# Distance matmuls of a graph layer in pairs, as 32-row tiles of the array

## The chip, the cores and the metric

The kernel runs on one core of a Trainium2 chip. The metric is the device time of one launch in microseconds (us). The engines are named as in the profile: PE is TensorE (PEld its weight loads), DVE is VectorE, ACT is ScalarE, POOL is GpSimd, SP issues the DMAs.

## The reference

Two layers on x (16 batches of 1024 nodes, 256 features). Layer 0 works on the first 25 nodes alone and takes the first 5% of the time. Layer 1, where the change lies, is per batch (h is the normalised, rectified x; conv, gates and the rest are cut):

```python
s = x @ w_se.T + b_se                       # three columns per node
sq = jnp.sum(s * s, axis=-1)
dist = sq[:, :, None] + sq[:, None, :] - 2.0 * jnp.einsum('bnd,bmd->bnm', s, s)
A = jnp.exp(-dist) * mask                   # mask is adj
msg = jax.nn.relu(x @ w_msg.T + b_msg)
x_nmp = jnp.einsum('bnm,bmd->bnd', A, msg)
```

## The kernel before

Layer 1 goes through the 16 batches in a software pipeline. The first and the last batch are written out, the other 14 are a loop of two batches per turn. Each engine has one program in a fixed order, and semaphores tie the programs together.

On PE a batch is, in this order: a 1x1 convolution (L1268), the messages (L1324), the transposed result of the batch before (L1293), the products of a 17-tap convolution (L1413), and the four gates (L1268). The convolution has two halves, m = 0 and m = 1, of 80 steps each, and a step is three matmuls of 256 or 257 columns. Other work is let in between steps by a table, `between`: the stacks (L1336) at step 16 of m = 0, the distance matmuls (`distances`, L1346), and the matmuls that pass the messages on (`passing`, L1361).

The matrix A of a batch is made in 16 pieces of 128 x 512. Piece j goes through five places: `distances(j)` on PE writes it into PSUM bank 6 (j even) or 7 (j odd); `exponential(j)` on ACT (L879) turns it into E[j % 2]; `weigh(j)` on DVE (L1094) multiplies E by adj; `high(j)` on ACT (L886) rounds it to a_hi; POOL subtracts (L821) to give a_lo. `exponential(j)` has to wait for the subtraction of piece j - 2, whose half of E it overwrites, and `distances(j)` has to wait for `exponential(j - 2)`, whose bank it overwrites. On ACT the order is exponential(1), high(0), exponential(2), high(1), and so on.

The contraction of a distance matmul has 24 rows: three embedding columns and a squared length, split into bf16 parts and combined in six pairs (`PAIRS`). DVE writes them into RS and LS (L1085, L1086), PE transposes these (L1336), ACT copies them into RT and LT (L873), and L1346 multiplies all 128 partitions of LT and RT, of which those past 24 hold zeros. On DVE these copies stand ahead of the two `split_sum` (L1015 to L1031), and those ahead of `weigh(0)`:

```python
split_sum(0)
split_sum(1)
for j in range(PIECES):
    weigh(j)
    if j == 2:
        even_part(0)
    if j == 3:
        odd_part(0)
    if j == 4 and not last:
        norm_stats(b + 1)
```

`even_part` and `odd_part` read convolution products and so wait for PE.

Of the kernel before, what the change touches and what calls it, by code (L numbers as in the profile page):

```python
# [22 lines left out]
ALU = mybir.AluOpType  # L23
# [3 lines left out]
P = 128  # L27
HALF = 512
# [17 lines left out]
def wait(engine, sem, value):  # L46

    if isinstance(value, int) and value <= 0:
        return
    engine.wait_ge(sem, value)  # L50


def build(nc, x, adj_t, adj_head, l0_w1, l0_w2, l0_b1, l0_b2, fusion_w, masks, ones_row, eye_d, weights, cols_d, row_d, out):
# [4 lines left out]
    T = N // P  # L58
# [6 lines left out]
    ADJ_RING = 4  # L65
    ROWS = NODES + 3
    MW = D + 3

    OFF_CONV1 = 0
    OFF_MSG = OFF_CONV1 + C * D  # L70
    OFF_IH = OFF_MSG + C * MW
    OFF_HH = OFF_IH + 2 * C * 3 * D
# [14 lines left out]
    with ExitStack() as ctx:  # L87
        def sem(name):
            return ctx.enter_context(nc.semaphore(name))

        def keep(name, shape, dt):
            return ctx.enter_context(nc.sbuf_tensor(name, shape, dt))
# [10 lines left out]
        gate_b = keep("gate_b", [P, 6], F32)  # L103
        row_b = keep("row_b", [P, MW], F32)
        half_neg = keep("half_neg", [P, 4 * NG], F32)
        ps = ctx.enter_context(nc.psum_tensor("ps", [P, 8, HALF], F32))
# [56 lines left out]
        with ExitStack() as l0:  # L163
            def sb(name, shape, dt=F32):
                return l0.enter_context(nc.sbuf_tensor(name, shape, dt))
# [424 lines left out]
        parts = [sb(f"part{i}", [P, T, 4], BF16) for i in range(3)]  # L590
        ssq = sb("ssq", [P, T, 3])
        nsq = sb("nsq", [P, T])
        RS = sb("RS", [P, T, P], BF16)
        LS = sb("LS", [P, T, P], BF16)
        RT = sb("RT", [P, N], BF16)
        LT = sb("LT", [P, N], BF16)
# [39 lines left out]
        pe_dist = sem("pe_dist")  # L636
# [12 lines left out]
        act_exp = sem("act_exp")  # L649
# [49 lines left out]
        BANK_DIST = (6, 7)  # L699
# [3 lines left out]
        PIECES = H * T  # L703
# [39 lines left out]
        def first(b):  # L743
            return isinstance(b, int) and b == 0
# [209 lines left out]
        def _(dve):  # L954
# [43 lines left out]
            def body(b, p, q, last):  # L998
# [34 lines left out]
                def message(t):  # L1033

                    bank = BANK_MSG[t % 4]
                    dve.wait_ge(pe_msg, T * b + t + 1)
                    nc.vector.scalar_tensor_tensor(emb[:, t, 0:3], ps[:, bank, D:MW], 1.0 / WSCALE, row_b[:, D:MW],
                                                   ALU.mult, ALU.add)
# [23 lines left out]
                n = 0  # L1062
# [17 lines left out]

                wait(dve, pe_stack, 2 * b)
                for k, (left, right) in enumerate(PAIRS):
                    if first(b) and left == 0:
                        nc.vector.memset(LS[:, :, 4 * k + 3:4 * k + 4], -1.0)
                    nc.vector.tensor_copy(RS[:, :, 4 * k:4 * k + 4], parts[right][:])  # L1085
                    ins = nc.vector.tensor_scalar(LS[:, :, 4 * k:4 * k + 3], parts[left][:, :, 0:3], 2.0, None, ALU.mult)  # L1086
                ins.then_inc(stack_done, 1)

                def weigh(j):
# [160 lines left out]
            hidden(0, 0, 0)  # L1250
            hidden(0, 0, 1)
            batches(dve, body)
            add_rows(B - 1, range(4))

        @block.tensor
        def _(pe):
            out_ins = [None, None]

            def weight(off, k, width, lo, n):

                at = off + k * width + lo
                return w_hi[:, at:at + n], w_lo[:, at:at + n]
# [34 lines left out]
            def body(b, p, q, last):  # L1297
# [19 lines left out]
                for t in range(T):  # L1317
                    if t >= 4:
                        pe.wait_ge(msg_f, T * b + t - 3)
                    for k in range(C):  # L1320
                        wh, wl = weight(OFF_MSG, k, MW, 0, MW)
                        cut = slice(t * P, (t + 1) * P)
                        for n, (v, w) in enumerate(((h_hi, wh), (h_hi, wl), (h_lo, wh))):
                            ins = nc.tensor.matmul(ps[:, BANK_MSG[t % 4], 0:MW], v[:, p, k, cut], w,  # L1324
                                                   start=(k == 0 and n == 0), stop=(k == C - 1 and n == 2))
# [10 lines left out]
                            ins = nc.tensor.transpose(ps[:, BANK_STACK[i], :].bitcast(BF16)[:, t * P:(t + 1) * P], src[:, t], eye_b[:])  # L1336
                        ins.then_inc(pe_stack, 1)

                def distances(j):

                    h, t = divmod(j, T)
                    if j == 0:
                        pe.wait_ge(act_stack, 2 * (b + 1))
                    if j >= 2:
                        pe.wait_ge(act_exp, PIECES * b + j - 1)
                    nc.tensor.matmul(ps[:, BANK_DIST[j % 2], :], LT[:, t * P:(t + 1) * P], RT[:, h * HALF:(h + 1) * HALF],  # L1346
                                     start=True, stop=True).then_inc(pe_dist, 1)

                def passing(j):

                    h, t = divmod(j, T)
                    if j == 0:
                        pe.wait_ge(pool_mlo, T * (b + 1))
                        wait(pe, out_done, 4 * b)
                    if j == T:
                        pe.wait_ge(c2_step, summed(b, 1, 6))
                    pe.wait_ge(pool_alo, PIECES * b + j + 1)
                    for d in range(C):
                        cut = slice(d * P, (d + 1) * P)
                        for n, (w, v) in enumerate(((m_hi, a_hi), (m_hi, a_lo), (m_lo, a_hi))):  # L1360
                            ins = nc.tensor.matmul(ps[:, BANK_NMP[h][d], :], w[:, t, cut], v[:, t],  # L1361
                                                   start=(t == 0 and n == 0), stop=(t == T - 1 and n == 2))
                    ins.then_inc(pe_piece, 1)


                between = {(0, 16): [stacks]}
                for t in range(T):
                    between.setdefault((0, 22 + 7 * t), []).append(lambda t=t: distances(t))
                    between.setdefault((1, 3 + 9 * t), []).append(lambda t=t: passing(t))
                    between.setdefault((1, 4 + 9 * t), []).append(lambda t=t: distances(T + t))  # L1370

                def place_free(m, name):

# [22 lines left out]
                for m in range(C):  # L1396
                    step = 0
                    for name, k in ORDER:
# [12 lines left out]
                        for a, col in enumerate(taps):  # L1411
                            for i, (w, v) in enumerate(((w_hi, seq_hi), (w_hi, seq_lo), (w_lo, seq_hi))):
                                ins = nc.tensor.matmul(ps[:, bank, at:at + width], w[:, col:col + P], v[:, k, s, a:a + width],  # L1413
                                                       start=(k == 0 and a == 0 and i == 0),
                                                       stop=(k == C - 1 and a == len(taps) - 1 and i == 2))
# [22 lines left out]
                def operand(off, k, hi, lo):  # L1438
# [5 lines left out]
                           lambda h, k=k: n_lo[h][:, k * HALF:(k + 1) * HALF]) for k in range(C)]  # L1444
# [27 lines left out]
            transposed(0, 0)  # L1472
            transposed(0, 1)
            batches(pe, body)
            pe.wait_ge(g_cand, 4 * B)
            pe.wait_ge(act_z, 4 * B)
# [62 lines left out]
```

## Time and profile before

| | before |
|---|---|
| median of three runs | 2396.5 us (2395.95 to 2397.6) |
| span of the profiled execution, first to last instruction | 2395.5 us |
| PE busy | 2304.4 us, 96% |
| DVE busy | 1422.3 us, 59% |
| ACT busy | 874.8 us, 37% |
| POOL busy | 537.1 us, 22% |
| mean granted clock of TensorE | 0.984 of full speed |

For the profiled execution the span is the time that is known; it is 1.0 us under the median of the runs. Busy shares are means over stages. One batch takes about 140 us, or 144 us where the loop turns. Times of a stretch are counted from the start of the span; the rows below are mostly of the third batch (number 2), whose convolution begins near 410 us.

### The profile page before, as it was taken

The page shows a single profiled execution, that of the slowest core. Times are in us where ns is not written, and L with a number is a line of the kernel's source. Part 1 is how long each engine was busy: PE and PEld are TensorE (multiplying, and loading weights), DVE is VectorE, ACT ScalarE, POOL GpSimd, SP SyncE. Part 2 cuts the span into 40 slices and gives each one's busy share as a digit, 9 for nine tenths or more (in the row PEclk, how much of TensorE's full clock was granted, in tenths as well). Part 3 has the DMA queues.
Part 4 walks back from the last instruction along what each step waited for, and adds up shares of the span by engine and source line. Part 5 has one row for each costly group of instructions (what it writes and reads, how often), then busy time and mean ns, then how long its engine had stood idle before and what let it go on. Part 6 is the DMA issues. An engine that isn't in the chain of part 4 may idle for free.

```text
span 2395.5 us, 41551 instructions
## 1 busy us (share of the span) xinstructions
PE 2304.4 (96%) x15188; PEld 1505.2 (63%) x15188; DVE 1422.3 (59%) x3077; ACT 874.8 (37%) x1538; POOL 537.1 (22%) x481
## 2 busy tenths in 40 slices
PE   6599999999999999999999999999999999999998
PEld 5475665747566485765747566574756647576673
DVE  6874664638467374745637465563846637474653
ACT  4342433324243332433334243332424333243431
POOL 1031221303122131311303122130312213131220
PEclk9799999999999999999999999999999999999998
DMA  5220211202121030211202021120211103021110
GB/s 194 88 61 27 67 58 45 71 11 88 36 63 62 11 98 18 85 40 46 71 18 93 23 73 53 44 72 18 85 33 63 62 11 98 18 85 40 38 51 27
DMA packets 68824, 134.53 MB, mean 56 GB/s; under 512 B 8438, under 2 KB 12150, under 8 KB 68598
## 3 DMA queue, kind: packets, MB, share of 16 engines
q1 hardware_dynamic: 65958, 128.96, 16.9%
q8 instruction: 134, 2.20, 0.4%
q10 hardware_dynamic: 2640, 2.62, 0.3%
q14 instruction: 92, 0.75, 0.1%
HBM read 114.32 MB, written 17.24 MB: 55 GB/s over the span
## 4 chain that ended last, share of the span: by engine, by line
issue 66%; POOL 18%; PE 11%; DVE 3%; ACT 1%; DMA 1%; POOLq 0%; SPq 0%; DVEq 0%; ACTq 0%
POOL a_lo L821 11%; PE ps L1413 4%; PE ps L1268 4%; POOL m_lo L817 3%; POOL a_hi L828 3%; PE ps L1361 2%; POOL rstd L811 1%; PE ps L508 0%; DVE w_lo L374 0%; PE ps L522 0%; PE ps L1346 0%; POOLq L820 0%; DMA w_raw<-in_weights 0%; DVE w_raw L388 0%; PE ps L557 0%
## 5 line engine op out<-in xcount | busy, mean ns | idle before, releaser
L1413 PE MATMUL ps<-seq_hi,w_hi 128*128 128x256 f16 (+1 forms) x2560 | 699.2, 273 | 0.2
L1413 PE MATMUL ps<-seq_hi,w_lo 128*128 128x256 f16 (+1 forms) x2560 | 698.3, 273 | 0.0
L1413 PE MATMUL ps<-seq_lo,w_hi 128*128 128x256 f16 (+1 forms) x2560 | 698.1, 273 | 0.0
L821 POOL TENSOR_TENSOR a_lo<-E,a_hi 128x512 f16<-128x512 f32 x256 | 310.4, 1215 | 697.6 <-ACT a_hi L886 697.4
L879 ACT ACTIVATE E<-ps,nsq 128x512 f32<-128x512 f32 x256 | 176.1, 688 | 484.3 <-PE ps L1346 348.6
L1094 DVE SCALAR_TENSOR_TENSOR E<-E,adj 128x512 f32<-128x512 f32 x256 | 203.6, 805 | 226.2 <-ACT E L879 226.0
L1413 PEld LDWEIGHTS ps<-seq_lo,w_hi 128*128 128x128 f16 x2560 | 250.2, 98 | 71.6
L828 POOL TENSOR_TENSOR a_hi<-h_hi,a_lo 128x512 f32<-128x512 f16 x64 | 85.7, 1339 | 930.9 <-ACT a_lo L947 930.9
L1413 PEld LDWEIGHTS ps<-seq_hi,w_hi 128*128 128x128 f16 x2560 | 249.4, 97 | 47.3 <-issue 2.1
L1413 PEld LDWEIGHTS ps<-seq_hi,w_lo 128*128 128x128 f16 x2560 | 249.1, 97 | 32.3
L1233 DVE SCALAR_TENSOR_TENSOR a_lo<-ps,a_lo 128x512 f32<-128x512 f32 x64 | 44.3, 692 | 372.5 <-PE ps L1268 369.2
L1361 PE MATMUL ps<-a_hi,m_lo 128*128 128x512 f16 x512 | 194.0, 379 | 0.0
L1361 PE MATMUL ps<-a_lo,m_hi 128*128 128x512 f16 x512 | 194.0, 379 | 0.0
L1361 PE MATMUL ps<-a_hi,m_hi 128*128 128x512 f16 x512 | 194.0, 379 | 0.0
L886 ACT ACTIVATE a_hi<-E 128x512 f16<-128x512 f32 x256 | 159.3, 622 | 62.0 <-DVE E L1094 62.0
L1268 PE MATMUL ps<-h_hi,w_hi 128*128 128x512 f16 x512 | 152.5, 379 | 5.4 <-ACT evac L846 2.5
L1268 PE MATMUL ps<-h_hi,w_lo 128*128 128x512 f16 x512 | 152.3, 379 | 0.0
L1268 PE MATMUL ps<-h_lo,w_hi 128*128 128x512 f16 x512 | 152.3, 379 | 0.0
L1268 PE MATMUL ps<-E,w_hi 128*128 128x512 f16 x384 | 145.5, 379 | 0.0
L1230 DVE SCALAR_TENSOR_TENSOR a_lo<-tr,a_lo 128x512 f32<-128x512 f32 x64 | 44.0, 687 | 167.6 <-ACT tr L939 167.6
L817 POOL TENSOR_TENSOR m_lo<-mf,m_hi 128x256 f16<-128x256 f32 x128 | 95.6, 763 | 124.3 <-ACT m_hi L868 121.2
L943 ACT ACTIVATE a_lo<-ps,gate_b 128x512 f32<-128x512 f32 x64 | 40.5, 684 | 208.1 <-PE ps L1268 208.1
(189 smaller groups left out, 3729.4 us busy)
## 6 DMA issues: line engine op xcount, KB each, us to landing
adj<-in_adj_t SPq DMA_DIRECT2D x256, 256.0 KB, 2.7
xrow<-in_x SPq DMA_DIRECT2D x16, 512.0 KB
tr<-in_x SPq DMA_DIRECT2D x32, 256.0 KB, 2.7
out<-c2f SPq DMA_DIRECT2D x32, 256.0 KB, 2.1
out<-tr SPq DMA_DIRECT2D x32, 256.0 KB, 2.4
xrow<-in_x SPq DMA_DIRECT2D x16, 484.0 KB
c2f<-in_x SPq DMA_DIRECT2D x32, 242.0 KB
w_raw<-in_weights SPq DMA_DIRECT2D x8, 512.0 KB, 4.8
```

The source lines that it names most:

```text
L817: nc.gpsimd.tensor_tensor(m_lo[:, t], mf[:, t % 4], m_hi[:, t], ALU.subtract).then_inc(pool_mlo, 1)
L821: nc.gpsimd.tensor_tensor(a_lo[:, j % T], E[:, j % 2], a_hi[:, j % T], ALU.subtract).then_inc(pool_alo, 1)
L828: nc.gpsimd.tensor_tensor(res[:, m, h * HALF:(h + 1) * HALF], h_hi[:, p, m, h * HALF:(h + 1) * HALF], cand[:, h], ALU.subtract).then_inc(p ...
L879: nc.scalar.activation(E[:, j % 2], ps[:, BANK_DIST[j % 2], :], ACT.Exp, bias=nsq[:, j % T:j % T + 1]).then_inc(act_exp, 1)
L886: nc.scalar.activation(a_hi[:, j % T], E[:, j % 2], ACT.Copy).then_inc(act_ahi, 1)
L943: nc.scalar.activation(tz[:, h], ps[:, BANK_Z[h], :], ACT.Tanh, bias=gate_b[:, 2 + m:3 + m], scale=0.5 / WSCALE).then_inc(act_z, 1)
L1094: nc.vector.scalar_tensor_tensor(E[:, j % 2], E[:, j % 2], ASCALE, adj[:, j % ADJ_RING], ALU.mult, ALU.mult).then_inc(a_done, 1)
L1230: nc.vector.scalar_tensor_tensor(cand[:, h], tr[:, h], 1.0, cand[:, h], ALU.add, ALU.mult).then_inc(g_rh, 1)
L1233: nc.vector.scalar_tensor_tensor(cand[:, h], ps[:, BANK_IN[h], :], 1.0 / WSCALE, cand[:, h], ALU.mult, ALU.add).then_inc(g_cand, 1)
L1268: out_ins[h] = nc.tensor.matmul(ps[:, bank, :], wt, v(h), start=(start and n == 0), stop=(stop and n == 2))
L1361: ins = nc.tensor.matmul(ps[:, BANK_NMP[h][d], :], w[:, t, cut], v[:, t], start=(t == 0 and n == 0), stop=(t == T - 1 and n == 2))
L1413: ins = nc.tensor.matmul(ps[:, bank, at:at + width], w[:, col:col + P], v[:, k, s, a:a + width], start=(k == 0 and a == 0 and i == 0), sto ...
```

## The change

RS and LS hold the 24 rows twice, at columns 0 to 23 and 32 to 55 of each group, so that after the transpose RT and LT hold them in partitions 0 to 31 and again in 32 to 63. Two distance matmuls, of pieces 2p and 2p + 1, follow each other: the first takes partitions 0 to 31 and bank 6, the second partitions 32 to 63 and bank 7. The pair stands at the place of its even piece. It waits for the exponentials of both pieces of the pair before it.

```diff
+    ROWS_TILE, TILES = 32, 2
...
                 for k, (left, right) in enumerate(PAIRS):
+                    rs, ls = (buf[:].rearrange("p t (g n) -> p t g n", n=ROWS_TILE)[:, :, 0:TILES] for buf in (RS, LS))
                     if first(b) and left == 0:
-                        nc.vector.memset(LS[:, :, 4 * k + 3:4 * k + 4], -1.0)
-                    nc.vector.tensor_copy(RS[:, :, 4 * k:4 * k + 4], parts[right][:])
-                    ins = nc.vector.tensor_scalar(LS[:, :, 4 * k:4 * k + 3], parts[left][:, :, 0:3], 2.0, None, ALU.mult)
+                        nc.vector.memset(ls[:, :, :, 4 * k + 3:4 * k + 4], -1.0)
+                    nc.vector.tensor_copy(rs[:, :, :, 4 * k:4 * k + 4],
+                                          parts[right][:].unsqueeze(2).to_broadcast([P, T, TILES, 4]))
+                    ins = nc.vector.tensor_scalar(ls[:, :, :, 4 * k:4 * k + 3],
+                                                  parts[left][:, :, 0:3].unsqueeze(2).to_broadcast([P, T, TILES, 3]),
+                                                  2.0, None, ALU.mult)
...
-                def distances(j):
-
-                    h, t = divmod(j, T)
-                    if j == 0:
+                def distances(pair):
+
+                    if pair == 0:
                         pe.wait_ge(act_stack, 2 * (b + 1))
-                    if j >= 2:
-                        pe.wait_ge(act_exp, PIECES * b + j - 1)
-                    nc.tensor.matmul(ps[:, BANK_DIST[j % 2], :], LT[:, t * P:(t + 1) * P], RT[:, h * HALF:(h + 1) * HALF],
-                                     start=True, stop=True).then_inc(pe_dist, 1)
+                    else:
+                        pe.wait_ge(act_exp, PIECES * b + 2 * pair)
+                    for g in range(TILES):
+                        h, t = divmod(2 * pair + g, T)
+                        tile = slice(ROWS_TILE * g, ROWS_TILE * (g + 1))
+                        nc.tensor.matmul(ps[:, BANK_DIST[g], :], LT[tile, t * P:(t + 1) * P], RT[tile, h * HALF:(h + 1) * HALF],
+                                         start=True, stop=True).then_inc(pe_dist, 1)
...
                 for t in range(T):
-                    between.setdefault((0, 22 + 7 * t), []).append(lambda t=t: distances(t))
+                    if t % 2 == 0:
+                        between.setdefault((0, 22 + 7 * t), []).append(lambda t=t: distances(t // 2))
                     between.setdefault((1, 3 + 9 * t), []).append(lambda t=t: passing(t))
-                    between.setdefault((1, 4 + 9 * t), []).append(lambda t=t: distances(T + t))
+                    if t % 2 == 0:
+                        between.setdefault((1, 4 + 9 * t), []).append(lambda t=t: distances((T + t) // 2))
```

On PE, at step 50 of half m = 0 and after it, the order before is this (piece 4, then piece 5 after seven steps):

```order
L1413 MATMUL ps<-seq_hi,w_lo 128x256
L1346 MATMUL ps<-RT,LT 128x512 [waits act_exp]
L1413 MATMUL ps<-seq_hi,w_hi 128x256
L1413 MATMUL ps<-seq_lo,w_hi 128x256
L1413 MATMUL ps<-seq_hi,w_lo 128x256
L1413 MATMUL ps<-seq_hi,w_hi 128x257 [waits sum_done,act_shifted]
...
L1413 MATMUL ps<-seq_hi,w_lo 128x257
L1346 MATMUL ps<-RT,LT 128x512 [waits act_exp]
```

In the changed kernel the same place holds both pieces, with L1353 for L1346 and L1422 for L1413:

```order
L1422 MATMUL ps<-seq_hi,w_lo 128x256
L1353 MATMUL ps<-RT,LT 128x512 [waits act_exp]
L1353 MATMUL ps<-RT,LT 128x512
L1422 MATMUL ps<-seq_hi,w_hi 128x256
L1422 MATMUL ps<-seq_lo,w_hi 128x256
L1422 MATMUL ps<-seq_hi,w_lo 128x256
L1422 MATMUL ps<-seq_hi,w_hi 128x257 [waits sum_done,act_shifted]
L1422 MATMUL ps<-seq_lo,w_hi 128x257
```

Piece 5 has moved up by 21 convolution matmuls to stand right behind piece 4, and the one wait in front of the two is now for the exponentials of pieces 2 and 3, where it was for that of piece 2 alone.

On DVE the end of the stack copies and what follows them is, before (six such pairs of a COPY and a TENSOR_SCALAR, of which the last stands here):

```order
L1085 COPY RS<-part 128x8x4
L1086 TENSOR_SCALAR LS<-part 128x8x3
L50 REGISTER_ALU
L1015 TENSOR_TENSOR mix<-evac 128x2x256 [waits c2_step]
L1016 TENSOR_TENSOR mix<-evac 128x256
```

And in the changed kernel:

```order
L1087 COPY RS<-part 128x8x2x4
L1089 TENSOR_SCALAR LS<-part 128x8x2x3
L50 REGISTER_ALU
L1016 TENSOR_TENSOR mix<-evac 128x2x256 [waits c2_step]
L1017 TENSOR_TENSOR mix<-evac 128x256
```

Nothing has moved there: each of the twelve copies writes twice as many elements.

## Rows read from the trace of the kernel before

**Rows 1.** The page: span, and busy time, share and instructions of PE.

```profile
span 2395.5 us, 41551 instructions
PE 2304.4 (96%) x15188; PEld 1505.2 (63%) x15188; DVE 1422.3 (59%) x3077; ACT 874.8 (37%) x1538; POOL 537.1 (22%) x481
```

**Rows 2.** The view of line L1346: instructions, duration in ns min/median/max, forms.

```profile
L1346 PEld LDWEIGHTS ps<-RT,LT x256: 95/98/98, 138.1 to 2319.2; 128*128 128x128 bf16 x128
L1346 PE MATMUL ps<-RT,LT x256: 377/379/380, 138.2 to 2319.3; 128*128 128x512 bf16 x128
```

**Rows 3.** Timeline of PE around piece 0 (start us, us, instruction).

```profile
418.24 0.38 PE L1346 MATMUL ps<-RT,LT 128*128 128x512 bf16 x1
418.46 0.27 PE L1413 MATMUL ps<-seq_hi,w_hi 128*128 128x257 f16 x1
```

**Rows 4.** View of all waits (us in total, times, longest).

```profile
PE ps L1324 <- DVE mf L1040: 26.2, 15, 3.4
```

**Rows 5.** Timeline of ACT: exponentials of pieces 2, 3, 5, 7.

```profile
426.09 0.69 ACT L879 ACTIVATE E<-ps,nsq 128x512 f32<-128x512 f32 x1 [0.78 <-POOL a_lo L821]
...
428.62 0.69 ACT L879 ACTIVATE E<-ps,nsq 128x512 f32<-128x512 f32 x1 [1.33 <-POOL a_lo L821]
...
433.73 0.69 ACT L879 ACTIVATE E<-ps,nsq 128x512 f32<-128x512 f32 x1 [1.37 <-POOL a_lo L821]
...
440.44 0.69 ACT L879 ACTIVATE E<-ps,nsq 128x512 f32<-128x512 f32 x1 [1.33 <-POOL a_lo L821]
```

**Rows 6.** Timeline of PE at pieces 4, 6, 8 and 9.

```profile
428.34 0.38 PE L1346 MATMUL ps<-RT,LT 128*128 128x512 bf16 x1
...
433.39 0.38 PE L1346 MATMUL ps<-RT,LT 128*128 128x512 bf16 x1
...
441.69 0.38 PE L1346 MATMUL ps<-RT,LT 128*128 128x512 bf16 x1
...
446.18 0.38 PE L1346 MATMUL ps<-RT,LT 128*128 128x512 bf16 x1
```

**Rows 7.** Timeline of DVE from the stack copies to the first weighting.

```profile
414.88 0.18 DVE L1086 TENSOR_SCALAR LS<-part 128x24 bf16<-128x24 bf16 x1
414.95 0.69 DVE L1015 TENSOR_TENSOR mix<-evac 128x512 f32<-128x512 f32 x1
...
421.87 1.55 DVE L1030 TENSOR_TENSOR seq_lo<-mix,seq_hi 128x1024 f16<-128x1024 f32 x2
423.34 1.28 DVE L1094 SCALAR_TENSOR_TENSOR E<-E,adj 128x512 f32<-128x512 f32 x2
```

**Rows 8.** Groups by line and engine: the subtraction on POOL.

```profile
L821 POOL TENSOR_TENSOR a_lo<-E,a_hi 128x512 f16<-128x512 f32 x256 | 310.4, 1215 | 697.6 <-ACT a_hi L886 697.4
```

**Rows 9.** Timeline of all engines, batch 3: piece 6 and exponential 5.

```profile
578.57 0.38 PE L1346 MATMUL ps<-RT,LT 128*128 128x512 bf16 x1
...
578.73 0.69 ACT L879 ACTIVATE E<-ps,nsq 128x512 f32<-128x512 f32 x1 [1.37 <-POOL a_lo L821]
```

**Rows 10.** The same of the last batch.

```profile
2279.66 0.38 PE L1346 MATMUL ps<-RT,LT 128*128 128x512 bf16 x1
...
2280.29 0.69 ACT L879 ACTIVATE E<-ps,nsq 128x512 f32<-128x512 f32 x1 [1.38 <-POOL a_lo L821]
```

**Rows 11.** Timeline where PE waits for ACT elsewhere (gates, 492 us).

```profile
491.59 0.60 ACT L846 ACTIVATE evac<-ps 128x512 f32<-128x512 f32 x1 [0.47 <-DVE E L1185]
492.24 0.11 PEld L1268 LDWEIGHTS ps<-h_hi,w_hi 128*128 128x128 f16 x2 [0.66 <-ACT evac L846]
```

**Rows 12.** DVE groups by line and form (busy us, mean ns).

```profile
L1030 DVE TENSOR_TENSOR seq_lo<-mix,seq_hi 128x257 f16<-128x257 f32 x32 | 13.4, 420 | 0.0
...
L1026 DVE CAST seq_hi<-mix 128x257 f16<-128x257 f32 x32 | 9.2, 287 | 0.0
L1026 DVE CAST seq_hi<-mix 128x1024 f16<-128x1024 f32 x32 | 22.2, 695 | 1.1
```

**Rows 13.** Timeline of PE at the stacks of batch 2.

```profile
415.37 0.61 PE L1336 MATMUL ps<-eye_b,RS 128*128 128x128 bf16 x8
```

## The prediction

> **What bounds the kernel now.** I read the page first. PE is busy for 2304.4 of 2395.5 us [rows 1], so PE's own program sets the time, and work taken off PE should show unless a wait takes its place. Next the view of the distance line: 256 matmuls, 379 ns each from start to modelled end, with a weight load of 98 ns [rows 2]. That duration is not what one costs. In the timeline of PE the next matmul starts 0.216 us after a distance matmul (418.24 to 418.46) [rows 3], since matmuls are pipelined. All 256 cost 256 x 0.216 = 55.3 us, and if each pair cost as much as one, 128 x 0.216 = 27.6 us would go.
>
> The view of waits says what can stand in the way. PE's one large wait in layer 1 is that of the messages for DVE, 26.2 us over 15 batches [rows 4]; there is no row in which PE waits for an exponential. So the wait in front of the distance matmuls costs nothing today, and the question is how much slack it has, since the change makes it wait for one exponential more.
>
> That slack is read from two timelines side by side. Exponential 3 of a batch starts at 428.62 and ends at 429.31; exponential 5 ends at 434.42 [rows 5]. The distance matmul of piece 4 starts at 428.34, that of piece 6 at 433.39 [rows 6]. So the exponentials that the changed kernel awaits at these two places end 0.97 and 1.03 us **after** PE gets there. Exponential 7 ends at 441.13, before piece 8 at 441.69. In the second half the matmuls are 4.5 us apart (441.69 to 446.18) [rows 6], room for the exponentials to keep up.
>
> Why are the exponentials late? Those of pieces 2, 3, 5 and 7 wait for POOL [rows 5], whose subtraction takes 1215 ns [rows 8]; exponential, rounding and subtraction follow each other piece by piece, at some 2.53 us per piece (426.09 to 428.62). The series starts only when DVE reaches its first weighting, at 423.34, straight behind its own sums [rows 7]. PE gives out pieces at the same pace, (433.39 - 428.34) / 2 = 2.52 [rows 6], so the delay isn't made up until the convolution's first half ends.
>
> **The change, part by part.**
>
> *Moved: the odd pieces.* They are given out earlier by 7 or 9 steps. That does not hasten exponential 3 or 5, which wait for POOL and not for PE. So pair 2 (pieces 4, 5) must wait until exponential 3 is done, and pair 3 until exponential 5. Pair 1 needs exponential 1 only, which is not in that series, and I take it to be done by then.
>
> The wait at pair 3 is the one that counts, as it absorbs what pair 2 lost. In batch 2 it is 1.03 us, and eight batches are like it; in batch 3 it is 579.42 - 578.57 = 0.85 [rows 9], and six are like that; in the last it is 2280.98 - 2279.66 = 1.32 [rows 10], and the first is like that. The mean is (8 x 1.03 + 6 x 0.85 + 2 x 1.32) / 16 = 1.00 us. To it I add 0.05 us from the end of an ACT instruction to the start on PE that waited for it (492.19 to 492.24) [rows 11].
>
> *Queued behind the waiting pair:* all of PE. DVE's `odd_part` needs products that come two steps after pair 2, so it begins up to 1 us later, and so do the weightings of pieces 4 and 5 behind it and exponential 7 in the end. But pair 4 has itself moved by the 1.3 us that pair 3 lost, so its slack of 441.69 - 441.13 = 0.56 us should hold.
>
> *Added: wider copies on DVE.* Six copies get 32 elements more, six get 24 more: 336 elements in all. DVE's cost per element is between (695 - 287) / 767 = 0.53 ns and (690 - 420) / 255 = 1.06 ns, for 512 and 257 elements [rows 7, 12], so 0.18 to 0.36 us. No row shows a copy of runs of four; I take 0.27. They stand in front of the sums and the first weighting with no gap [rows 7], so the whole series of exponentials moves by it. The stacks on PE start at 415.37 [rows 13], and the last copy would end at 415.33 instead of 415.06: no wait there to speak of, and if there is one, pair 2's wait absorbs it.
>
> *Changed: the cost of a pair.* Before, two matmuls cost 0.432 us. Every matmul of the trace uses the whole array (128*128), so no row shows a 32-row tile, nor a change between the two shapes. From below: two tiles side by side cost one interval, 0.216. From above: the array runs empty first (379 - 216 = 163 ns), loads (98), runs the tiles one after the other (216 + 379) and loads again with nothing beside it (98): 0.954. I take 0.379, the duration of one matmul from start to end: both run together, and the next full-width matmul begins when they are out. It is nearer to the lower end, because waits already empty the array ahead of two pairs of eight.
>
> The Trainium skill, "TensorE: Matmul & The Clock Gate", Part 3, has a pack last one matmul's duration plus about 4 ns for each further tile; with the row's 379 ns that would be 0.383 us, an estimate, and the sum would be 0.3 us larger. No run here shows it yet.
>
> *The sum.* Pairs 0 to 2 lie ahead of the wait at pair 3, so what they save is lost in it; pairs 3 to 7 count. Per batch: 1.00 + 0.05 + 0.27 + 5 x (0.379 - 0.432) = 1.32 - 0.265 = 1.055 us. Over 16 batches 16.9 us. Against the profiled span, 2395.5, that is 2412.4; the median of the runs lies 1.0 above the span, so **2413.4 us**, 0.7% slower. A difference under 0.2% (4.8 us) could not be told from no change.
>
> Other ends of the same sum: with a pair at 0.216 and the copies at 0.18, it is 1.23 - 1.08 = 0.15 us per batch, 2399. Beyond a pair cost of 0.49 PE reaches pair 3 later than exponential 5 and is the bound from pair 2 on, whose mean lateness is 0.97 - 0.03 = 0.94 us if the batches differ there as at pair 3: 0.94 + 0.05 + 0.27 + 6 x (cost - 0.432). At 0.954 with copies at 0.36 that is 4.48 us per batch, 2468.
>
> **The rivals.**
>
> *The tiles run one after the other.* The change then doesn't do what it says: a pair costs 0.432, nothing is saved and the wait stays: 1.32 x 16 = 21.1, **2417.6**. For it: two matmuls in a row always start 0.216 apart in the trace; against it, those use the same rows.
>
> *The array empties at both changes of shape.* 163 ns to empty, 98 for the exposed load, 379 for the pair, 98 for the next load: 0.738. Per batch 1.26 + 6 x 0.306 = 3.10, 49.5 in all, **2446**; without the loads 0.542, 1.92 per batch, 2427. For it: between two steps of full-width matmuls every pair makes two changes. Against it: today loads lie beside running matmuls (63% of the span for PEld), and no row shows that a smaller tile ends this. The Trainium skill, "TensorEngine Tiling (Array Packing)", Tiling Modes, says that changing the tiling mode, not just the tile, drains the engine; this is the case of that rule, and no row of before can test it.
>
> *Break-even.* A pair costs 0.22 and five pairs give back 1.06 of the 1.23 to 1.32 us: **2399 to 2401**, no change that can be told.
>
> *Faster.* PE's busy share speaks for it: with no wait at all, 27.6 us less, **2369**. It decides at pair 3: if the lateness there, 1.05 and the copies, were under 5 x 0.216 = 1.08 us, the kernel would gain. That needs a series of exponentials at least 0.25 us earlier than the rows show, and nothing in the change moves DVE's first weighting forward.
>
> **How the numbers follow.** Forecast, a pair at 0.23 to 0.54 with overlap (2402 to 2427): 38%. One after the other: 18%. Emptied at both changes (2427 to 2468): 25%. Break-even: 13%. Faster: 6%. The range leaves out half of the break-even and most of the faster case below, and the upper part of the emptied case above: 2399 to 2444, the last being a pair at 0.72. The forecast's own range is 2402 to 2427. Faster by over 0.2% 0.06, within 0.13, slower 0.81.
>
> **What would show it.** The view of waits gets a row in which PE waits for exponential L879, some 1.4 us at pair 2 in each batch and 0.1 at pair 3, about 24 in all, none in the second half. The exponentials' series starts 0.2 to 0.4 us later against the stacks. The start of the pair's second matmul tells overlap (a few ns to 0.1 us after the first) from one after the other (0.216), and the time from the pair's first start to the next L1413 is its cost; second-half pairs show it without a wait. I am wrong if PE shows no such wait, if that cost is beyond 0.54, or if the wait at pair 4 appears because DVE's `odd_part` comes later than reckoned.

## The result, and the profile after

The changed kernel takes **2411.2 us** (median of 4 runs, 2410.5 to 2412.1), the kernel before 2397.05 beside it (4 runs): ratio 1.006, 95% interval 1.0046 to 1.0075. The forecast was 2413.4, slower, in a range of 2399 to 2444.

The page of the profiled execution, for [rows 1]: the span grows by 14.8 us, PE's busy time does not grow.

```profile
span 2410.3 us, 41537 instructions
PE 2304.7 (96%) x15188; PEld 1480.6 (61%) x15188; DVE 1443.5 (60%) x3077; ACT 873.2 (36%) x1538; POOL 539.5 (22%) x481
```

The view of the distance line, now L1353, for [rows 2]. The form tells that the tiles are there: 32 rows by 128 columns, with the same duration as a full-width matmul.

```profile
L1353 PEld LDWEIGHTS ps<-RT,LT x256: 90/90/91, 139.0 to 2329.8; 32*128 32x128 bf16 x128
L1353 PE MATMUL ps<-RT,LT x256: 384/385/386, 139.0 to 2329.8; 32*128 32x512 bf16 x128
```

The view of all waits now has the row that the prediction named; no row of before answers to it.

```profile
PE ps L1353 <- ACT E L880: 15.5, 18, 1.1
```

Of the 18, 16 stand at pair 2, one in each batch, and two at pair 3, in the first and the last batch; none stands in the second half. The row holds 15.5 us where the prediction said about 24. It counts only the idle time behind the modelled end of the matmul before (0.97 us at pair 2 below), so that the short wait at pair 3 of the other batches is not in it. The timeline of PE at pairs 2 and 3 of batch 2, and that of ACT at exponentials 3 and 5:

```profile
431.56 0.27 PE L1422 MATMUL ps<-seq_hi,w_lo 128*128 128x256 f16 x1
432.80 0.39 PE L1353 MATMUL ps<-RT,LT 32*128 32x512 bf16 x2 [0.97 <-ACT E L880]
433.12 0.28 PE L1422 MATMUL ps<-seq_hi,w_hi 128*128 128x256 f16 x1
...
437.64 0.27 PE L1422 MATMUL ps<-seq_hi,w_lo 128*128 128x256 f16 x1
437.94 0.39 PE L1353 MATMUL ps<-RT,LT 32*128 32x512 bf16 x2
438.26 0.28 PE L1422 MATMUL ps<-seq_hi,w_hi 128*128 128x256 f16 x1
```

```profile
432.05 0.69 ACT L880 ACTIVATE E<-ps,nsq 128x512 f32<-128x512 f32 x1 [1.33 <-POOL a_lo L822]
...
437.20 0.69 ACT L880 ACTIVATE E<-ps,nsq 128x512 f32<-128x512 f32 x1 [1.41 <-POOL a_lo L822]
```

Exponential 3 ends at 432.74 and pair 2 starts at 432.80; exponential 5 ends at 437.89 and pair 3 starts at 437.94. Both pairs start when the exponential lets them, 0.05 to 0.06 us later, and the exponentials still wait for POOL, at the pace of [rows 5].

What a pair costs is read in the second half, where PE does not wait. Timeline of PE at pair 4, and the view of busy time by stretch (count of instructions in brackets) for line L1353 alone:

```profile
446.03 0.27 PE L1422 MATMUL ps<-seq_hi,w_lo 128*128 128x256 f16 x1
446.23 0.39 PE L1353 MATMUL ps<-RT,LT 32*128 32x512 bf16 x2
446.55 0.28 PE L1422 MATMUL ps<-seq_hi,w_hi 128*128 128x257 f16 x1
```

```profile
446.20:446.25 0.05, 0.02 (x2) 0.02 (x2) 1.00 0.00 0
446.25:446.40 0.15, 0.15 (x2) 0.07 (x2) 1.00 0.00 0
```

Both tiles are at work before 446.25, and the merged row of the two lasts 0.39 us where one alone lasts 0.385. So they do run side by side. But the pair starts 0.20 us after the last convolution matmul, which a full-width matmul follows after 0.11 (piece 8 before, shown below), and the next convolution matmul comes 0.32 us after the pair's start, where one matmul's interval is 0.216. Some 0.1 us is lost at either change of shape, and the 0.216 us that the second tile saves are gone.

```profile
441.58 0.27 PE L1413 MATMUL ps<-seq_hi,w_lo 128*128 128x256 f16 x1
441.69 0.38 PE L1346 MATMUL ps<-RT,LT 128*128 128x512 bf16 x1
```

To see what a batch lost I take the stretch from the first stack transpose to the last convolution matmul, which has all pairs in it. Before, [rows 13] begin it at 415.37 and the row below ends it: 61.74 us. After it takes 481.54 - 418.71 = 62.83.

```profile
477.11 0.27 PE L1413 MATMUL ps<-seq_hi,w_lo 128*128 128x256 f16 x1
```

```profile
418.71 0.28 PE L1341 MATMUL ps<-eye_b,RS 128*128 128x128 bf16 x2
...
481.54 0.27 PE L1422 MATMUL ps<-seq_hi,w_lo 128*128 128x256 f16 x1
```

So this batch lost 1.09 us. Of the first 15 batches ten are like it, four lost 0.91 and the first 1.47, and together their stretches grew from 926.0 to 942.0 us, 1.07 per batch. The last batch lost 1.47 too. The four are of the six batches with the smaller lateness of [rows 9]; the other two of the six lost 1.09 and stand behind the two turns of the loop at which the clock stayed at full speed (below).

The wider copies on DVE, for [rows 7]: from the first copy to the sums it was 414.95 - 414.02 = 0.93 us and is 1.03. The first weighting follows the sums by 8.39 us before (414.95 to 423.34) and 8.37 after.

```profile
414.02 0.18 DVE L1085 COPY RS<-part 128x32 bf16<-128x32 bf16 x1
```

```profile
417.36 0.18 DVE L1087 COPY RS<-part 128x64 bf16<-128x64 bf16 x1
...
418.39 0.69 DVE L1016 TENSOR_TENSOR mix<-evac 128x512 f32<-128x512 f32 x1
...
426.76 1.29 DVE L1099 SCALAR_TENSOR_TENSOR E<-E,adj 128x512 f32<-128x512 f32 x2
```

### The profile page after: what moved, and what is told of

The parts are those of the page before. It is cut to its first block, busy times and chain, and to the rows that moved or that the text cites. A ratio compares the mean times of both kernels' runs of the same rounds, so it can differ in the third digit from the quotient of the medians.

```text
span 2410.3 us, 41537 instructions
## 1 busy us (share of the span) xinstructions
PE 2304.7 (96%) x15188; PEld 1480.6 (61%) x15188; DVE 1443.5 (60%) x3077; ACT 873.2 (36%) x1538; POOL 539.5 (22%) x481
## 4 chain that ended last, share of the span: by engine, by line
issue 66%; POOL 18%; PE 10%; DVE 4%; ACT 1%; DMA 0%; POOLq 0%; SPq 0%; DVEq 0%; ACTq 0%
POOL a_lo L822 11%; PE ps L1273 4%; POOL m_lo L818 3%; POOL a_hi L829 3%; PE ps L1422 3%; PE ps L1368 2%; POOL rstd L812 1%; PE ps L509 0%; PE ps L523 0%; DVE w_lo L375 0%; PE ps L558 0%; POOLq L821 0%; DMA w_raw<-in_weights 0%; ACT a_hi L887 0%; DVE a_hi L1248 0%
## 5 line engine op out<-in xcount | busy, mean ns | idle before, releaser
L1422 PE MATMUL ps<-seq_hi,w_hi 128*128 128x256 f16 (+1 forms) x2560 | 700.7, 274 | 0.3
L1422 PE MATMUL ps<-seq_hi,w_lo 128*128 128x256 f16 (+1 forms) x2560 | 698.4, 273 | 0.0
L1422 PE MATMUL ps<-seq_lo,w_hi 128*128 128x256 f16 (+1 forms) x2560 | 698.0, 273 | 0.0
L880 ACT ACTIVATE E<-ps,nsq 128x512 f32<-128x512 f32 x256 | 174.0, 686 | 439.7 <-PE ps L1353 243.3
L1422 PEld LDWEIGHTS ps<-seq_hi,w_hi 128*128 128x128 f16 x2560 | 249.2, 97 | 75.3 <-issue 28.9
L1422 PEld LDWEIGHTS ps<-seq_lo,w_hi 128*128 128x128 f16 x2560 | 250.4, 98 | 42.9
L1422 PEld LDWEIGHTS ps<-seq_hi,w_lo 128*128 128x128 f16 x2560 | 248.9, 97 | 32.5
```

Of the source, the lines that this page charges most:

```text
L880: nc.scalar.activation(E[:, j % 2], ps[:, BANK_DIST[j % 2], :], ACT.Exp, bias=nsq[:, j % T:j % T + 1]).then_inc(act_exp, 1)
```

## The experiments

Each kernel was timed against the kernel before on the same chip. "Stage" is the stretch above, in the third batch: 61.74 us before.

**Pairs 2 and 3 four steps later.** The only edit to the changed kernel:

```diff
-                        between.setdefault((0, 22 + 7 * t), []).append(lambda t=t: distances(t // 2))
+                        between.setdefault((0, 22 + 7 * t + 4 * (t >= 4)), []).append(lambda t=t: distances(t // 2))
```

> The changed kernel with pairs 2 and 3 of the first half four steps later (steps 54 and 68 instead of 50 and 64). Theory (the loss is PE's wait for exponentials 3 and 5; a pair of tiles costs what two full-width matmuls cost, 0.43 us): four steps are 1.3 us, more than the wait of 1.2 us, so the rows in which PE waits for L880 nearly vanish and the time returns to that of before plus the wider copies (16 x 0.09 = 1.4 us), 2398 to 2400. Rival (the loss is the price of changing the array's shape, the wait only shows it): the number of changes is the same, so about 2411.

Measured: 2397.2 us, ratio 0.9997 (0.9988 to 1.0006), no change to the kernel before. The row in which PE waits for L880 ahead of a distance matmul is gone from the view of waits; what is left there is a row of weight loads of L1353, with 0.2 us as its longest, as long as a change of shape leaves that queue idle at places without a wait. Timeline of PE at pair 2, and the ends of the stage:

```profile
417.00 0.61 PE L1341 MATMUL ps<-eye_b,RS 128*128 128x128 bf16 x8
...
431.17 0.27 PE L1422 MATMUL ps<-seq_hi,w_lo 128*128 128x257 f16 x1
431.37 0.39 PE L1353 MATMUL ps<-RT,LT 32*128 32x512 bf16 x2
431.69 0.28 PE L1422 MATMUL ps<-seq_hi,w_hi 128*128 128x257 f16 x1
...
478.69 0.27 PE L1422 MATMUL ps<-seq_hi,w_lo 128*128 128x256 f16 x1
```

The pair comes 0.20 us behind the convolution, as in the second half, and the stage is 61.69. With all eight pairs of tiles in place and no wait, the loss is gone: it was the wait. And the gain isn't there either: 926.0 us in the 15 stages of before are 925.5 here, 0.5 / (15 x 8) = 4 ns per pair. A pair of tiles costs 0.432 - 0.004 = 0.428 us. Where no pair waits, the wider copies cost nothing that shows.

**Pairs and waits alone, full width.** Single copies of the rows, and in `distances`:

```diff
-    ROWS_TILE, TILES = 32, 2
+    ROWS_TILE, TILES = 32, 1
...
-                    for g in range(TILES):
+                    for g in range(2):
                         h, t = divmod(2 * pair + g, T)
-                        tile = slice(ROWS_TILE * g, ROWS_TILE * (g + 1))
+                        tile = slice(0, P)
```

> Pairs at the places and with the waits of the changed kernel, but full-width matmuls and single copies of the rows. Theory (the wait): the time of the changed kernel less the wider copies, 2410, with the same wait at pair 2 of about 1 us per batch. Rival (tiles do save 0.2 us per pair and the wait hides it): five pairs times 0.2 times 16 = 16 us more than the changed kernel, 2427. Rival (the shape changes are the loss): no change of shape is left, so about 2397.

Measured: 2415.0 us, ratio 1.0071 (1.0057 to 1.0084). The pairing with its wait, without any tile, already makes the kernel slower, by 17 us; the tiles are not the cause. It is 5 us over the figure of the theory. The stages of 15 batches explain 1.9 us of that (943.9 against 942.0 of the changed kernel). The granted clock stayed at full speed at one of the six turns of the loop here and at two in the changed kernel, which bears on the rest; it was not taken apart further. Timeline of PE at pair 2:

```profile
432.05 0.27 PE L1422 MATMUL ps<-seq_hi,w_lo 128*128 128x256 f16 x1
433.18 0.60 PE L1353 MATMUL ps<-RT,LT 128*128 128x512 bf16 x2 [0.86 <-ACT E L880]
433.62 0.27 PE L1422 MATMUL ps<-seq_hi,w_hi 128*128 128x256 f16 x1
```

Here the next convolution matmul follows 0.44 us after the pair's start; with tiles, at a pair that had to wait, it was 0.32. Where PE stands anyway, only the second change of shape costs, so a waiting pair of tiles saves some 0.1 us over a waiting pair at full width.

**Single tiles at the old places.** Places and waits of the kernel before, each matmul a 32-row tile:

```diff
-                def distances(pair):
+                def distances(j):
 
-                    if pair == 0:
+                    if j == 0:
                         pe.wait_ge(act_stack, 2 * (b + 1))
-                    else:
-                        pe.wait_ge(act_exp, PIECES * b + 2 * pair)
-                    for g in range(TILES):
-                        h, t = divmod(2 * pair + g, T)
+                    if j >= 2:
+                        pe.wait_ge(act_exp, PIECES * b + j - 1)
+                    for g in (j % 2,):
+                        h, t = divmod(j, T)
...
```

The lines that place the matmuls in `between` are those of the kernel before.

> Every distance matmul alone at its place and with its wait of the kernel before, but as a 32-row tile (even pieces in partitions 0 to 31, odd ones in 32 to 63). Theory (the two tiles of a pair run together and two changes of shape cost 0.2 us): each of 256 pays it, 256 x 0.21 = 54 us on top of 2398, so about 2452, with 0.43 us on PE for one. Rival (tiles run one after the other and the change of shape is free, which also gives 0.43 us per pair): one costs 0.22 us and the time is 2398 to 2399.

Measured: 2450.2 us, ratio 1.0219 (1.0205 to 1.0233). Timeline of PE at piece 1, and the ends of the stage (65.06 us):

```profile
423.05 0.61 PE L1341 MATMUL ps<-eye_b,RS 128*128 128x128 bf16 x8
...
428.55 0.28 PE L1420 MATMUL ps<-seq_hi,w_lo 128*128 128x257 f16 x1
428.76 0.39 PE L1353 MATMUL ps<-RT,LT 32*128 32x512 bf16 x1
429.07 0.28 PE L1420 MATMUL ps<-seq_hi,w_hi 128*128 128x257 f16 x1
...
488.11 0.27 PE L1420 MATMUL ps<-seq_hi,w_lo 128*128 128x256 f16 x1
```

One tile leaves the same two gaps around it as a pair, 0.21 and 0.31. The stage is 65.06 - 61.74 = 3.32 us longer for 16 tiles: 0.208 us each, so one tile costs 0.216 + 0.208 = 0.424. A pair costs 0.428. The second tile is nearly free, and the visit costs 0.21.

**Both matmuls of a pair on the same rows.** As in the first experiment, but:

```diff
-                        tile = slice(ROWS_TILE * g, ROWS_TILE * (g + 1))
+                        tile = slice(0, ROWS_TILE)
```

> Both matmuls of a pair on the same tile, partitions 0 to 31 (pairs 2 and 3 four steps later, so that PE does not wait). Theory (tiles overlap only on different rows, and the price of 0.21 us is paid once per visit): a pair costs 0.216 + 0.216 + 0.21 = 0.64 us, 8 x 0.21 x 16 = 27 us more than with two tiles, 2424, stage 63.4 us per batch. Rival (price per matmul): 0.85 us, 2451. Rival (second matmul free on the same rows too): 2397.

Measured: 2423.1 us, ratio 1.0109 (1.0093 to 1.0124). Timeline of PE at pair 4:

```profile
444.49 0.27 PE L1422 MATMUL ps<-seq_hi,w_lo 128*128 128x256 f16 x1
444.69 0.60 PE L1353 MATMUL ps<-RT,LT 32*128 32x512 bf16 x2
445.23 0.28 PE L1422 MATMUL ps<-seq_hi,w_hi 128*128 128x257 f16 x1
```

The two now take 0.60 us and the next matmul comes 0.54 after the first one's start: they run one after the other, and the two gaps are paid once; the stage is 63.40, (63.40 - 61.69) / 8 = 0.21 us more per pair. It is the different rows that let tiles overlap; the price is per visit and not per matmul.

**64-row tiles.** As in the first experiment, with:

```diff
-    ROWS_TILE, TILES = 32, 2
+    ROWS_TILE, TILES = 64, 2
```

> Pairs of 64-row tiles (partitions 0 to 63 and 64 to 127), pairs 2 and 3 four steps later so that PE does not wait. Theory (a visit to another shape costs 0.21 us whatever the tile's height): the same as with 32-row tiles at these places, 2397, convolution stage 61.7 us per batch. Rival (the price goes with the height, half as much for 64 rows): 8 x 0.1 x 16 = 13 us less, 2384, stage 60.9.

Measured: 2397.1 us, ratio 0.9998 (0.9989 to 1.0007). Timeline of PE at pair 4:

```profile
443.55 0.27 PE L1422 MATMUL ps<-seq_hi,w_lo 128*128 128x256 f16 x1
443.75 0.39 PE L1353 MATMUL ps<-RT,LT 64*128 64x512 bf16 x2
444.08 0.28 PE L1422 MATMUL ps<-seq_hi,w_hi 128*128 128x257 f16 x1
```

The same gaps: the price does not go with the tile's height.

**Groups of four in the first half.** If a visit costs 0.21 us whatever it holds, it should hold more. In the second half only two banks are free. In the first half four are, until the message passing begins, so that is moved by eight steps:

```diff
-    ROWS_TILE, TILES = 32, 2
+    ROWS_TILE, TILES = 32, 4
...
-        BANK_DIST = (6, 7)
+        BANK_DIST = (6, 7, 4, 5) * 2 + (6, 7) * 4
...
+                    elif j0 == 4:
+                        pe.wait_ge(act_exp, PIECES * b + 4)
...
-                    if t % 2 == 0:
-                        between.setdefault((0, 22 + 7 * t), []).append(lambda t=t: distances(t // 2))
-                    between.setdefault((1, 3 + 9 * t), []).append(lambda t=t: passing(t))
+                    if t % 4 == 0:
+                        between.setdefault((0, 22 + 34 * (t // 4)), []).append(lambda t=t: distances(t, 4))
+                    between.setdefault((1, 11 + 9 * t), []).append(lambda t=t: passing(t))
```

Not shown are the waits for banks 4 and 5: the first group waits until their last reader is done, and the message passing waits for the exponentials of the first half.

> First half in two groups of four 32-row tiles (rows four times, banks 6, 7, 4, 5, at steps 22 and 56), second half in pairs as in the changed kernel, message passing of the first half eight steps later so that banks 4 and 5 are free. Theory (a group of any size costs one matmul and two changes, 0.43 us): a group of four costs 0.43 instead of 0.86, so 2 x 0.43 x 16 = 13.8 us less than before, 2397 + 3 for the copies - 14 = 2386, if no wait appears. Rival (tiles don't run together): 2400. A wait of 1 us at the second group or ahead of the message passing would add 16 us to either.

Measured: **2380.8 us**, ratio 0.993 (0.9916 to 0.9944): faster than both kernels. Timeline of PE at the second group of four, and the ends of the stage (60.87 us):

```profile
413.04 0.62 PE L1341 MATMUL ps<-eye_b,RS 128*128 128x128 bf16 x8
...
427.45 0.27 PE L1426 MATMUL ps<-seq_hi,w_lo 128*128 128x257 f16 x1
427.66 0.39 PE L1356 MATMUL ps<-RT,LT 32*128 32x512 bf16 x4
427.99 0.28 PE L1426 MATMUL ps<-seq_hi,w_hi 128*128 128x257 f16 x1
...
473.91 0.27 PE L1426 MATMUL ps<-seq_hi,w_lo 128*128 128x256 f16 x1
```

Four matmuls leave the same gaps, 0.21 and 0.33, and take the same 0.39 us. The stage is 0.87 us shorter than before, some 0.43 for each group of four, and 0.87 x 16 = 13.9 us in all. No distance matmul waits for an exponential. The span is shorter by more, 2395.5 - 2378.2 = 17.3 us. The rest came mostly at the turns of the loop, where at two of six the granted clock stayed at full speed, as in the changed kernel.

## Why the prediction was right, and where its terms were not

*The wait.* The step from two timelines of the kernel before to a wait at pairs 2 and 3 held in place and cause, and in size but for the copies: PE waits at pair 2 and shortly at pair 3, in every batch, and pair 3 starts 0.05 us after exponential 5. Two experiments show that it is the cause: taking it away by four steps of place brings back the time of before, and the pairs alone, without tiles, lose as much. The batches differ as [rows 9, 10] said (1.09, 0.91 and 1.47 us), though four and not six are of the 0.91 kind. Pair 4 does not wait.

*The pair's cost, mis-sized.* The forecast took 0.379 us, one emptying of the array; away from a wait it is 0.428. A change of shape costs some 0.1 us on the way in and 0.1 on the way out. The forecast put nothing on the way in, so in form the rival of an array that empties at both changes was right, and the forecast was not. In size 0.428 lies between the two and nearer to the forecast: that rival's lower price, 0.542, counted 163 ns for each emptying and was too high. The Trainium skill, "TensorEngine Tiling (Array Packing)", Tiling Modes, says that a change of mode drains the engine; by that rule the trace agrees that a change costs time, 0.21 us for the two of a visit. "TensorE: Matmul & The Clock Gate", Part 3, has each further tile at about 4 ns; the trace agrees, with 4 ns between one tile (0.424) and two (0.428).

*The copies, mis-sized.* They cost 0.10 us per batch instead of 0.27. Six copies with 64 elements in place of 32 and six with 48 in place of 24 add 336 elements in 0.10 us, 0.3 ns per element, which is under the 0.53 that I took as the lower end.

*The sum.* The two misses cancel, and that is luck: the copies came out cheaper and the pairs dearer by nearly the same. In a batch like the third the forecast was 1.03 + 0.05 + 0.27 - 5 x 0.053 = 1.09 us and the measured stage is 1.09: pair 3 starts 19.23 us after the stacks instead of 18.02. These 1.21 us are the lateness 1.03, the 0.05 to the start, and 0.13 by which exponential 5 came later (19.18 us after the stacks instead of 19.05; 0.10 of it are the copies). Of them it gives back 0.10 at pair 3 itself, where the first change of shape hides under the wait, and 4 x 0.004 later. The stages of 15 batches account for 942.0 - 926.0 = 16.0 us, and the last batch for 1.47 more: 17.5, where the forecast had 16.9.

*What the sum left out.* The span grew by less than the stages, by 14.8 us, though the part ahead of the first stacks took 0.8 us more. So about 3.5 us came back, and they did so at the turns of the loop, where PE waits for DVE for about 3 us in either kernel. In two of the six turns the granted clock stayed at full speed after the wait, where in the profiled execution of before it had fallen. The forecast had no term for the clock. The view by stretch (busy time of PE, PEld, DVE, ACT and POOL, count of instructions in brackets, then the granted clock), one such turn of before, and the same turn of after:

```profile
1684.00:1699.00 15.00, 14.60 (x115) 12.32 (x116) 12.14 (x50) 7.24 (x19) 5.76 (x8) 0.79 0.37 112
```

```profile
1693.00:1708.00 15.00, 11.90 (x115) 10.40 (x114) 12.38 (x50) 9.59 (x22) 6.13 (x8) 1.00 0.34 109
```

In either stretch 115 matmuls keep PE busy, for 14.6 us at a mean granted clock of 0.79 and for 11.9 at 1.00. No experiment was made on this. The granted clocks on record point to the change rather than to chance: 0.985 to 0.987 in all four runs of the changed kernel, 0.982 to 0.985 in the 30 runs of the kernel before that stand beside the experiments. Why the clock should go with the change stays open.

## What to carry to other kernels

Before work is moved earlier to stand beside other work, read the slack of the wait it takes along: the end of the releaser against the start of the place, in the timelines of the old kernel, and not the old kernel's wait, which was nil. An engine at 96% is not hurried by giving it less to do ahead of a place where it must wait for others. And small tiles amid full-width matmuls paid per visit here: at 512 columns one lost, two barely paid for the visit, four gained.

## What the runs showed of the hardware

A visit of 32-row or 64-row tiles between full-width matmuls of 128 rows cost 0.21 us on top of one matmul, with one, two or four tiles in it (0.424, 0.428 and about 0.43 us at 512 columns; 64-row tiles were run in pairs only). Two matmuls on the same 32 rows ran one after the other (0.60 us), on different rows together (0.39). The weight load of a full-width distance matmul starts together with the convolution matmul before it, 0.11 us ahead of its own matmul (the first row below, piece 8 of before). The load of a tile starts 0.20 us after the convolution matmul before it (446.23 against 446.03), together with its own matmul. The first full-width load after the tiles starts with its own matmul too (446.55):

```profile
441.58 0.10 PEld L1346 LDWEIGHTS ps<-RT,LT 128*128 128x128 bf16 x1
```

```profile
446.23 0.09 PEld L1353 LDWEIGHTS ps<-RT,LT 32*128 32x128 bf16 x2 [0.21 <-issue]
446.55 0.10 PEld L1422 LDWEIGHTS ps<-seq_hi,w_hi 128*128 128x128 f16 x1 [0.23 <-DVE mix L1154]
```

So neither load runs ahead of its matmul, the tiles' or the one after them, and the gaps lie there in time. Whether the late load makes the gap, or the change of shape holds up both, no run here shows.
